# Layer norm statistics from a row-wise load of x, mask and maximum in one instruction, and three fewer zero products at the head of a four-block transformer kernel

## Chip, cores and metric

The program runs on the 8 cores of one Trainium2 chip, each core with its own batch entry and the same weights. No core talks to another. The metric is device time in microseconds (us) of the slowest core; lower is better. The kernel before takes 150.71 us, the median of 3 runs (150.58 to 150.88).

## What is computed

Each core has x (128 rows, 256 features), a context (128 rows, 256 features) and a mask over the context rows. Cut to what matters:

```python
x = x + tanh(g_xattn[0]) * xattn0(layernorm(x), ctx, mask)   # softmax(x ctx^T / 16, masked) ctx
x = x + tanh(g_ffn[0])   * moe0(layernorm(x))                # 8 experts, width 1024, top 2, gelu
x = x + tanh(g_xattn[1]) * xattn1(layernorm(x), ctx)         # sigmoid attention over features
x = x + tanh(g_ffn[1])   * moe1(layernorm(x))                # 64 experts, width 176, top 6, silu, + shared
```

In the first block the scores are `layernorm(x) ctx^T / 16`; masked context rows count as -1e30, and a row with nothing unmasked reads zero. All is float32.

## The kernel before

Every expert is computed for every row, so all weights (some 41 MB for each core) are read once from memory. They come in units of 512 hidden columns: units 0 to 15 are the 8 experts of the first mixture, the rest the 64 experts of the second. A "pair" is one DMA of 1 MB: the up weights of unit v+1 and the down weights of unit v, in a ring of 12 slots. All pairs are issued on SP's queue, in order, with the small gate load, `sh_up_sb` and `sh_down_sb` (the shared expert's weights) between pairs 15 and 16.

**The head** (block 1) runs before the weights stream through TensorE. Two DMAs start it: `packed[:, X_T:CTX_T]`, x by feature, on SP's queue (semaphore `first_in`), and `packed[:, CTX_T:GATE1]`, context, mask and small operands, on ACT's queue (`second_in`). ACT's queue then issues `b2`. TensorE multiplies zeros (`keep_warm(WARM_START)`, L369), then by its program: mean over features (L373), x turned to rows through the identity into `ps_o[1]` (L377), scores (L383), the context's mean (L386), the context turned to rows (L389), a copy of the centred x into two banks (L394), x turned a second time to be accumulated on (L398), one more product of zeros (L399), the turn of `probs` (L401), the spread of a per-row factor over all partitions (L404), the read products (L408, L411), and then `up(0)` (L297). VectorE (DVE) subtracts the mean (L696), takes `bn_stats` and `bn_aggr` of the turned x (L602, L603), puts the unmasked scores into `masked` with `copy_predicated` (L702), takes the maximum (L703) and the factors. GpSimd (POOL) computes `rstd` by a power (L242) and `score_scale` (L254). ScalarE (ACT) does `ctx_low` (L525), `ctx_c` (L528) and then the exponential (L531), in that order.

**The units.** For each unit TensorE does `up` (16 matmul passes at L297), ACT the gelu (L504) and the upper half of the split of the down weights (L482), DVE the lower half (L608) and the split of the hidden values (L626, L618), and TensorE the down products (L323 to L325). `down0(v)` waits for both splits. DVE's work for unit 0 is preceded by `shift0()` (L632 to L634), the router's shift.

**Between the mixtures.** When the last down product of mixture 1 is done, DVE adds expert 7 (`add_expert(E0 - 1)`, L669). On DVE's queue `lower_shared()` (L613) stands ahead of it, and that waits for ACT's `upper_shared()` (L487), which waits for the load of `sh_down_sb`. ACT then does `upper_weights(FIRST1)` (L482), which waits for pair 16, before its half of `xn` (L552), which TensorE's second product at L440 needs:

```python
add_expert(E0 - 2)
lower_shared()
add_expert(E0 - 1)
```

Of the kernel before, what the change touches and what calls it, by code (L numbers as in the profile page):

```python
# [20 lines left out]
NEG = -1e30  # L21

LEAST_MAX, LEAST_SUM = -1e29, 1e-30
# [24 lines left out]
GATE1 = B1 + FIRST1 * CHUNKS  # L48
PACK = GATE1 + KD * E1

WARM_START, WARM_SOFTMAX0, WARM_NORM2 = 8, 1, 2

ROUTE_STEP, TURN_STEP, B2_STEP = 1, 4, 6
# [14 lines left out]
def split_in(v):  # L69

    return range(split_by(v), min(split_by(v + 1), FIRST1 if v < FIRST1 else UNITS))
# [12 lines left out]
    return v + 1 if v < FIRST1 else v + 3  # L84

def flamingo_kernel(nc, pack, b2, w_first, w_pairs, w_last, w_sh_up, w_sh_down, out):
    with ExitStack() as stack:
        def sb(name, shape, dt=F32):
            return stack.enter_context(nc.sbuf_tensor(name, shape, dt))  # L90

        def sem(name):
            return stack.enter_context(nc.semaphore(name))

        packed = sb("packed", [P, PACK])
        x_in_t = packed[:, X_T:CTX_T].rearrange("p (k s) -> p k s", k=KD)
        ctx_t = packed[:, CTX_T:MASK].rearrange("p (k m) -> p k m", k=KD)
        mask_sb = packed[:, MASK:GAINS].bitcast(U8)
        ctx_tg = sb("ctx_tg", [P, KD, S])
        ctx_rows = sb("ctx_rows", [P, D])  # L100
# [6 lines left out]
        xs = x_rows[:]  # L107
# [8 lines left out]
        ctx_c = sb("ctx_c", [P, D])  # L116
        ctx_low = sb("ctx_low", [P, 1])
# [3 lines left out]
        ident = sb("ident", [P, P])  # L121
# [5 lines left out]
        stats = sb("stats", [P, 9])  # L127
        mean_var = sb("mean_var", [P, 2])
        rstd = sb("rstd", [P, 1])

        masked = sb("masked", [P, S + 1])
        zeros = nc.const_aps.tensor(0.0, (P, P), F32)

        probs = sb("probs", [P, S + 1])
        probs_t = sb("probs_t", [P, S])
        probs_g = sb("probs_g", [P, S])
# [2 lines left out]
        neg_max = sb("neg_max", [P, 1])  # L139
        row_sum = sb("row_sum", [P, 1])  # L140
        row_inv = sb("row_inv", [P, 1])
        row_gain = sb("row_gain", [P, 1])
        row_gate = sb("row_gate", [P, 1])
        score1 = sb("score1", [P, KD, D])

# [23 lines left out]
        def bank(name):  # L169
# [15 lines left out]
        rows_turned, ctx_turned, ctx_rows_ready, gain_ready, gain_spread, probs_g_ready = (  # L185
            sem(n) for n in ("rows_turned", "ctx_turned", "ctx_rows_ready", "gain_ready", "gain_spread", "probs_g_ready"))
# [75 lines left out]
        def _(pe):  # L262
            def keep_warm(times):
                for _ in range(times):
                    nc.tensor.matmul(ps_up[2][:, 0:P], zeros, zeros, start=True, stop=True)  # L265
# [106 lines left out]
            for k in range(KD):  # L372
                m = nc.tensor.matmul(ps_a[:, 0:S], mean_of[:], x_in_t[:, k, :], start=k == 0, stop=k == KD - 1)  # L373
            m.then_inc(mean_done, 1)

            for k in range(KD):
                m = nc.tensor.matmul(ps_o[1][:, k * P:(k + 1) * P], x_in_t[:, k, :], ident[:], start=k == 0,  # L377
                                     stop=k == KD - 1)
            m.then_inc(rows_turned, 1)
            pe.wait_ge(second_in, 16)  # L380
            pe.wait_ge(xc_ready, 1)
            for k in range(KD):
# [9 lines left out]

            for k in range(KD):
                nc.tensor.matmul(ps_up[k][:, 0:S], ident[:], xc_t[:, k, :], start=True, stop=False)  # L394

            pe.wait_ge(var_ready, 1)
            for k in range(KD):
                nc.tensor.matmul(ps_o[1][:, k * P:(k + 1) * P], x_in_t[:, k, :], ident[:], start=k == 0, stop=False)  # L398
            keep_warm(WARM_SOFTMAX0)  # L399
            pe.wait_ge(probs_ready, 1)  # L400
            nc.tensor.transpose(ps_b[:, 0:S], probs[:, 0:S], ident[:]).then_inc(probs_turned, 1)  # L401
            pe.wait_ge(gain_ready, 1)
            pe.wait_ge(ctx_low_ready, 1)
            nc.tensor.transpose(ps_m[:, 0:S], row_gain[:].broadcast_to([P, P]), ident[:]).then_inc(gain_spread, 1)  # L404
            pe.wait_ge(probs_g_ready, 1)
            pe.wait_ge(ctx_c_ready, 1)
            for k in range(KD):
# [69 lines left out]
        def _(act):  # L477
# [29 lines left out]
            def silu(at, task, chunks):  # L507
# [4 lines left out]
                if at == SHARED_PLACE:  # L512
# [3 lines left out]
                                     ).then_inc(act_done, 1)  # L516

            act.dma_start(packed[:, CTX_T:GATE1], pack[:, CTX_T:GATE1]).then_inc(second_in, 16)
            act.dma_start(b2_sb[:], b2).then_inc(b2_in, 16)
            nc.scalar.preload_act_table(ACT.Exp)  # L520
            act.wait_ge(second_in, 16)
# [1 line left out]

            act.wait_ge(ctx_mean_done, 1)
            nc.scalar.activation(ctx_low[:], ps_m[:, 0:1], ACT.Copy, scale=-1.0).then_inc(ctx_low_ready, 1)  # L525
            act.wait_ge(ctx_low_ready, 1)
            act.wait_ge(ctx_turned, 1)
            nc.scalar.activation(ctx_c[:], ps_a[:, 0:D], ACT.Identity, bias=ctx_low[:]).then_inc(ctx_c_ready, 1)  # L528
            act.wait_ge(max_ready, 1)
            act.wait_ge(scale_ready, 1)  # L530
            nc.scalar.activation(probs[:, 0:S], masked[:, 0:S], ACT.Exp, bias=neg_max[:], scale=score_scale[:]  # L531
                                 ).then_inc(probs_ready, 1)
            act.wait_ge(probs_turned, 1)
            nc.scalar.activation(probs_t[:], ps_b[:, 0:S], ACT.Copy).then_inc(probs_t_ready, 1)
            for k in range(KD):
# [52 lines left out]
        def _(dve):  # L588
            count = [0]

            def link(ins):

                count[0] += 1
                ins.then_inc(vec, 1)
                dve.wait_ge(vec, count[0])

            def count_in(ins):
                count[0] += 1
                ins.then_inc(vec, 1)
# [22 lines left out]
            def split_hidden0(v):  # L622
                dve.wait_ge(act_done, v + 1)
                if v >= HID_SLOTS:
                    dve.wait_ge(down_done, v - HID_SLOTS + 1)
                link(nc.vector.tensor_copy(hid_hi[:, v % HID_SLOTS], hid[:, v % 2]))  # L626
                lower_hidden(v, CHUNKS)

            def shift0():
                dve.wait_ge(logits_done, 1)  # L630
                dve.wait_ge(rstd_ready, 2)
                link(nc.vector.scalar_tensor_tensor(logits[:], ps_m[:, 0:E0], rstd[:], gate_b, ALU.mult, ALU.add))  # L632
                link(nc.vector.tensor_reduce(row_max[:], logits[:], AX_X, ALU.max))
                nc.vector.tensor_scalar(shifted[:], logits[:], row_max[:], None, ALU.subtract  # L634
                                        ).then_inc(shifted_ready, 1)
# [51 lines left out]
            nc.vector.memset(masked[:, 0:S], NEG)  # L687
            nc.vector.memset(masked[:, S:S + 1], LEAST_MAX)
# [6 lines left out]
            dve.wait_ge(mean_done, 1)  # L695
            nc.vector.tensor_tensor(xc_t[:], x_in_t, ps_a[:, 0:S].unsqueeze(1).broadcast_to([P, KD, S]), ALU.subtract  # L696
                                    ).then_inc(xc_ready, 1)
            dve.wait_ge(rows_turned, 1)
            statistics(ps_o[1][:, 0:D])
            dve.wait_ge(second_in, 16)  # L700
            dve.wait_ge(score0_done, 1)
            link(nc.vector.copy_predicated(masked[:, 0:S], mask_sb, ps_o[0][:, 0:S]))  # L702
            link(nc.vector.tensor_reduce(row_max[:], masked[:], AX_X, ALU.max))  # L703
            dve.wait_ge(rstd_ready, 1)
            nc.vector.scalar_tensor_tensor(neg_max[:], row_max[:], -float(D) ** -0.5, rstd[:], ALU.mult, ALU.mult
                                           ).then_inc(max_ready, 1)

            dve.wait_ge(gains_ready, 1)
            count_in(nc.vector.tensor_scalar(row_gate[:], row_max[:], LEAST_MAX, tanh_g[:, 0:1], ALU.is_gt, ALU.mult))
            dve.wait_ge(ctx_c_ready, 1)  # L710
            nc.vector.tensor_copy(ctx_rows[:], ps_a[:, 0:D]).then_inc(ctx_rows_ready, 1)
            dve.wait_ge(probs_ready, 1)
            link(nc.vector.tensor_reduce(row_sum[:], probs[:], AX_X, ALU.add))
            link(nc.vector.reciprocal(row_inv[:], row_sum[:]))
            nc.vector.tensor_tensor(row_gain[:], row_inv[:], row_gate[:], ALU.mult).then_inc(gain_ready, 1)

            dve.wait_ge(probs_t_ready, 1)
            dve.wait_ge(gain_spread, 1)  # L720
            nc.vector.tensor_tensor(probs_g[:], probs_t[:], ps_m[:, 0:S], ALU.mult).then_inc(probs_g_ready, 1)
            dve.wait_ge(read0_done, 1)
            statistics(ps_o[1][:, 0:D])
            count_in(nc.vector.tensor_copy(xs, ps_o[1][:, 0:D]))
# [7 lines left out]
                                    rstd_on_all[:].unsqueeze(1).broadcast_to([P, CHUNKS, S]), ALU.mult  # L732
                                    ).then_inc(normal_ready, 1)
            lower_weights(0)
            shift0()
            for v in range(FIRST1):
                split_hidden0(v)
                for u in split_in(v):
                    lower_weights(u)
                if v == ROUTE_STEP:  # L740
                    route0()
                if v == B2_STEP:
                    dve.wait_ge(b2_done, 1)
# [140 lines left out]
```

## Time and profile before

| What | Value |
|---|---|
| Profiled execution, its own time | 150.43 us |
| Span of its slowest core | 148.6 us |
| Spans of the 8 cores | 147.9 to 148.6 us |
| TensorE busy | 143.0 us, 96% of the span |
| DVE, ACT, POOL busy | 111.3, 92.6, 5.1 us |
| Read from memory | 41.42 MB, 280 GB/s over the span |

The time of an execution is its span and about 1.8 us around it. The span is told from each core's first instruction. Times in the trace are from that start; "start us, us" in a row are the start and the duration.
### The profile page before, as it was taken

Reading aid. Unit: us, or ns where it says so; the run is one execution under the profiler, and the core shown is the slowest. Engines: PE = TensorE matmul, PEld = TensorE weight load, DVE = VectorE, ACT = ScalarE, POOL = GpSimd, SP = SyncE. Lnnn points to the kernel's source line nnn. Section 1 sums busy time; section 2 is a strip of 40 time slices with the busy share of each in tenths; the row PEclk is TensorE's granted clock in tenths of the full one; section 3 lists DMA queues with packets and bytes.
Section 4 is the critical chain, followed back from the end, with each engine's and each line's share of the span. In section 5 each row is a group of like instructions: output and inputs, shape, how many; then the busy total and the mean of one; then the engine's idle time right before and its main releaser. Section 6 shows DMA issues by size and latency. Waiting matters only on the chain.

```text
span 148.6 us, 2934 instructions; the slowest of 8 cores (147.9 to 148.6 us)
## 1 busy us (share of the span) xinstructions
PE 143.0 (96%) x1110; PEld 136.3 (92%) x1110; DVE 111.3 (75%) x197; ACT 92.6 (62%) x169; POOL 5.1 (3%) x15
## 2 busy tenths in 40 slices
PE   7979999999999999979999999999999999999992
PEld 8869999989999999977999999999999999999992
DVE  0447999878898687867689987776777776777762
ACT  3147966656767768387659876556666556666330
POOL 2101400000000000010100000000000000000000
PEclk9999999999999999999999999999999999999999
DMA  3999999999999999999999999999999999300001
GB/s 116 241 289 322 331 342 326 326 333 353 342 324 368 326 327 333 335 346 351 329 342 349 337 337 326 309 340 337 309 329 355 335 331 352 149 0 0 4 0 35
DMA packets 6509, 41.74 MB, mean 281 GB/s; under 512 B 728, under 2 KB 1248, under 8 KB 1760
## 3 DMA queue, kind: packets, MB, share of 16 engines
q1 hardware_dynamic: 6336, 41.36, 83.7%
q10 hardware_dynamic: 160, 0.20, 0.4%
q8 instruction: 9, 0.15, 0.4%
q14 instruction: 4, 0.03, 0.1%
HBM read 41.42 MB, written 0.13 MB: 280 GB/s over the span
## 4 chain that ended last, share of the span: by engine, by line
PE 70%; DMA 19%; SPq 5%; DVE 2%; ACT 1%; issue 1%; DVEq 0%; ACTq 0%
PE ps_up L297 34%; DMA sh_down_sb<-in_w_sh_down 19%; PE ps_o L334 14%; PE ps_o L336 7%; PE ps_up L265 3%; SPq L229 2%; SPq L230 2%; PE ps_up L309 2%; PE ps_o L323 1%; PE ps_o L325 1%; PE ps_o L324 1%; SPq L221 1%; PE ps_up L357 1%; DVE sh_split L613 1%; PE ps_m L453 1%
## 5 line engine op out<-in xcount | busy, mean ns | idle before, releaser
L297 PE MATMUL ps_up<-xt,weights_sb 128*128 128x128 f32 x592 | 71.8, 275 | 0.0
L297 PEld LDWEIGHTS ps_up<-xt,weights_sb 128*128 128x128 f32 x592 | 69.1, 192 | 0.9
L608 DVE TENSOR_TENSOR split<-weights_sb,split 128x1024 fp32r<-128x1024 f32 x38 | 46.3, 1220 | 1.4 <-ACT split L482 1.1
L482 ACT ACTIVATE split<-weights_sb 128x1024 fp32r<-128x1024 f32 x38 | 40.0, 1057 | 3.1 <-DMA weights_sb<-in_w_pairs 3.1
L334 PE MATMUL ps_o<-split,hid_hi 128*128 128x512 f32 x84 | 32.0, 415 | 0.0
L618 DVE TENSOR_TENSOR hid_lo<-hid,hid_hi 128x512 fp32r<-128x512 f32 (+1 forms) x38 | 26.0, 685 | 1.0 <-ACT hid_hi L492 0.5
L515 ACT ACTIVATE act_sb<-ps_up 128x512 f32<-128x512 f32 x21 | 12.5, 596 | 19.3 <-PE ps_up L297 19.3
L504 ACT ACTIVATE hid<-ps_up,packed 128x128 f32<-128x128 f32 x60 | 17.1, 370 | 11.2 <-PE ps_up L297 11.2
L679 DVE TENSOR_TENSOR hid<-act_sb,comb_t 128x512 f32<-128x512 f32 x21 | 14.5, 692 | 12.8 <-ACT act_sb L515 12.8
L336 PE MATMUL ps_o<-split,hid_lo 128*128 128x256 f32 x84 | 23.5, 280 | 0.0
L323 PE MATMUL ps_o<-split,hid_hi 128*128 128x256 f32 x68 | 20.4, 300 | 0.0
L324 PE MATMUL ps_o<-split,hid_hi 128*128 128x256 f32 x68 | 19.2, 283 | 0.0
L325 PE MATMUL ps_o<-split,hid_lo 128*128 128x256 f32 x68 | 19.2, 283 | 0.0
L334 PEld LDWEIGHTS ps_o<-split,hid_hi 128*128 128x128 f32 x84 | 15.8, 189 | 2.9
L336 PEld LDWEIGHTS ps_o<-split,hid_lo 128*128 128x128 f32 x84 | 15.9, 190 | 0.0
L492 ACT ACTIVATE hid_hi<-hid 128x512 fp32r<-128x512 f32 (+1 forms) x22 | 13.6, 616 | 3.0 <-DVE hid L790 1.7
L323 PEld LDWEIGHTS ps_o<-split,hid_hi 128*128 128x128 f32 x68 | 13.0, 191 | 0.5 <-issue 0.3
L324 PEld LDWEIGHTS ps_o<-split,hid_hi 128*128 128x128 f32 x68 | 13.0, 191 | 0.0
L325 PEld LDWEIGHTS ps_o<-split,hid_lo 128*128 128x128 f32 x68 | 13.0, 191 | 0.0
L626 DVE CAST hid_hi<-hid 128x512 fp32r<-128x512 f32 x16 | 6.8, 425 | 5.1 <-ACT hid L504 3.0
L265 PE MATMUL ps_up<-const-float32-0.0 128*128 128x128 f32 x22 | 4.8, 387 | 0.8 <-PEq L876 0.8
L265 PEld LDWEIGHTS ps_up<-const-float32-0.0 128*128 128x128 f32 x22 | 4.3, 292 | 0.7 <-issue 0.7
(152 smaller groups left out, 85.6 us busy)
## 6 DMA issues: line engine op xcount, KB each, us to landing
weights_sb<-in_w_pairs SPq DMA_DIRECT2D x37, 1024.0 KB, 27.8
sh_up_sb<-in_w_sh_up SPq DMA_DIRECT2D x1, 768.0 KB, 29.2
weights_sb<-in_w_first SPq DMA_DIRECT2D x1, 512.0 KB, 6.0
weights_sb<-in_w_last SPq DMA_DIRECT2D x1, 512.0 KB, 23.5
sh_down_sb<-in_w_sh_down SPq DMA_DIRECT2D x1, 384.0 KB, 28.4
packed<-in_pack ACTq DMA_DIRECT2D x1, 190.0 KB, 3.6
packed<-in_pack SPq DMA_DIRECT2D x1, 128.0 KB, 3.4
out_x<-x_rows SPq DMA_DIRECT2D x1, 128.0 KB, 1.7
```

The costliest lines, as they stand in the source:

```text
L297: m = nc.tensor.matmul(dst[:, c * S:(c + 1) * S], up_of(v)[:, k, c * P:(c + 1) * P], (xr_t if v == 0 else xt)[:, k, :], start=k == 0, stop ...
L323: nc.tensor.matmul(dst, hi, weights[:, 0, cols], start=start and c == 0, stop=False)
L324: nc.tensor.matmul(dst, hi, weights[:, 1, cols], start=False, stop=False)
L325: m = nc.tensor.matmul(dst, lo, weights[:, 0, cols], start=False, stop=stop and c == CHUNKS - 1)
L334: nc.tensor.matmul(dst[:].rearrange("p (h d) -> p h d", h=2), hi, weights[:, :, cols], start=start and c == 0, stop=False)
L336: m = nc.tensor.matmul(dst[:, D:2 * D], lo, weights[:, 0, cols], start=False, stop=stop and c == chunks - 1)
L482: nc.scalar.activation(split[:, v % SPLIT_SLOTS, 0, :], down_of(v), ACT.Copy).then_inc(w_hi, 1)
L492: nc.scalar.activation(hid_hi[:, at % HID_SLOTS, 0:chunks, :], hid[:, at % 2, 0:chunks, :], ACT.Copy).then_inc(hid_hi_done, 1)
L504: m = nc.scalar.activation(hid[:, v % 2, c, :], src, ACT.Gelu_apprx_tanh, bias=packed[:, col:col + 1])
L608: nc.vector.tensor_tensor(split[:, slot, 1, :], down_of(v), split[:, slot, 0, :].bitcast(F32), ALU.subtract).then_inc(w_lo, 1)
L618: nc.vector.tensor_tensor(hid_lo[:, slot, 0:chunks, :], hid[:, at % 2, 0:chunks, :], hid_hi[:, slot, 0:chunks, :].bitcast(F32), ALU.subtra ...
L679: nc.vector.tensor_tensor(hid[:, at % 2], act_sb[:, at % 2], comb1_t[:].unsqueeze(1).broadcast_to([P, CHUNKS, S]), ALU.mult).then_inc(scal ...
```

## The change

- `WARM_START` is 6 in place of 8, and the product of zeros before the softmax is gone.
- x is loaded a second time, by rows (128 x 256 float32), into `x_rows` on ACT's queue, after the context and before `b2`; the first statistics read it there. The turn of x for the statistics (L377) is gone.
- `masked` is set to 0 where unmasked, by a `copy_predicated` from zeros ahead of the statistics; one `tensor_tensor_reduce` then adds the scores and takes the maximum (from `LEAST_MAX` on), in place of `copy_predicated` and `tensor_reduce`.
- The exponential stands ahead of `ctx_c` on ACT's queue, and `ctx_c` reads `ctx_rows` (SBUF), not the bank; DVE's copy to `ctx_rows` waits for the turn alone.
- The factor that is spread is 1/sum; the gate is multiplied in by the `scalar_tensor_tensor` that makes `probs_g`. The product `row_gain` is gone.
- x's second turn (L398) is issued after the spread (L404).
- `shift0()` is done after `split_hidden0(0)`.

```diff
-WARM_START, WARM_SOFTMAX0, WARM_NORM2 = 8, 1, 2
+WARM_START, WARM_NORM2 = 6, 2
...
-            for k in range(KD):
-                m = nc.tensor.matmul(ps_o[1][:, k * P:(k + 1) * P], x_in_t[:, k, :], ident[:], start=k == 0,
-                                     stop=k == KD - 1)
-            m.then_inc(rows_turned, 1)
...
-            pe.wait_ge(var_ready, 1)
-            for k in range(KD):
-                nc.tensor.matmul(ps_o[1][:, k * P:(k + 1) * P], x_in_t[:, k, :], ident[:], start=k == 0, stop=False)
-            keep_warm(WARM_SOFTMAX0)
             pe.wait_ge(probs_ready, 1)
             nc.tensor.transpose(ps_b[:, 0:S], probs[:, 0:S], ident[:]).then_inc(probs_turned, 1)
-            pe.wait_ge(gain_ready, 1)
+            pe.wait_ge(inv_ready, 1)
             pe.wait_ge(ctx_low_ready, 1)
-            nc.tensor.transpose(ps_m[:, 0:S], row_gain[:].broadcast_to([P, P]), ident[:]).then_inc(gain_spread, 1)
+            nc.tensor.transpose(ps_m[:, 0:S], row_inv[:].broadcast_to([P, P]), ident[:]).then_inc(inv_spread, 1)
+            pe.wait_ge(var_ready, 1)
+            for k in range(KD):
+                nc.tensor.matmul(ps_o[1][:, k * P:(k + 1) * P], x_in_t[:, k, :], ident[:], start=k == 0, stop=False)
...
             act.dma_start(packed[:, CTX_T:GATE1], pack[:, CTX_T:GATE1]).then_inc(second_in, 16)
+            act.dma_start(xs, x_by_rows).then_inc(x_in, 16)
             act.dma_start(b2_sb[:], b2).then_inc(b2_in, 16)
...
-            act.wait_ge(ctx_low_ready, 1)
-            act.wait_ge(ctx_turned, 1)
-            nc.scalar.activation(ctx_c[:], ps_a[:, 0:D], ACT.Identity, bias=ctx_low[:]).then_inc(ctx_c_ready, 1)
             act.wait_ge(max_ready, 1)
             act.wait_ge(scale_ready, 1)
             nc.scalar.activation(probs[:, 0:S], masked[:, 0:S], ACT.Exp, bias=neg_max[:], scale=score_scale[:]
                                  ).then_inc(probs_ready, 1)
+            act.wait_ge(ctx_low_ready, 1)
+            act.wait_ge(ctx_rows_ready, 1)
+            nc.scalar.activation(ctx_c[:], ctx_rows[:], ACT.Identity, bias=ctx_low[:]).then_inc(ctx_c_ready, 1)
...
-            dve.wait_ge(rows_turned, 1)
-            statistics(ps_o[1][:, 0:D])
             dve.wait_ge(second_in, 16)
+            count_in(nc.vector.copy_predicated(masked[:], mask_sb, zeros))
+            dve.wait_ge(x_in, 16)
+            statistics(xs)
             dve.wait_ge(score0_done, 1)
-            link(nc.vector.copy_predicated(masked[:, 0:S], mask_sb, ps_o[0][:, 0:S]))
-            link(nc.vector.tensor_reduce(row_max[:], masked[:], AX_X, ALU.max))
+            link(nc.vector.tensor_tensor_reduce(masked[:], ps_o[0][:, 0:S], masked[:], 1.0, LEAST_MAX, ALU.add, ALU.max,
+                                                row_max[:]))
...
-            dve.wait_ge(ctx_c_ready, 1)
+            dve.wait_ge(ctx_turned, 1)
             nc.vector.tensor_copy(ctx_rows[:], ps_a[:, 0:D]).then_inc(ctx_rows_ready, 1)
             dve.wait_ge(probs_ready, 1)
             link(nc.vector.tensor_reduce(row_sum[:], probs[:], AX_X, ALU.add))
-            link(nc.vector.reciprocal(row_inv[:], row_sum[:]))
-            nc.vector.tensor_tensor(row_gain[:], row_inv[:], row_gate[:], ALU.mult).then_inc(gain_ready, 1)
+            nc.vector.reciprocal(row_inv[:], row_sum[:]).then_inc(inv_ready, 1)
...
-            nc.vector.tensor_tensor(probs_g[:], probs_t[:], ps_m[:, 0:S], ALU.mult).then_inc(probs_g_ready, 1)
+            nc.vector.scalar_tensor_tensor(probs_g[:], probs_t[:], row_gate[:], ps_m[:, 0:S], ALU.mult, ALU.mult
+                                           ).then_inc(probs_g_ready, 1)
...
             lower_weights(0)
-            shift0()
             for v in range(FIRST1):
                 split_hidden0(v)
+                if v == 0:
+                    shift0()
```

## Rows read from the trace of the kernel before

**Rows 1.** Spans of the cores, and mean granted TensorE clock.

```profile
core 0: 148.6 us, clock 1.000
core 1: 148.0 us, clock 0.999
...
core 5: 148.6 us, clock 1.000
```

**Rows 2.** Timeline of core 5, head, TensorE: start, duration, engine, line, operation.

```profile
0.76 3.75 PE L265 MATMUL ps_up<-const-float32-0.0 128*128 128x128 f32 x16 [0.76 <-PEq L876]
4.30 1.06 PE L373 MATMUL ps_a<-packed,mean_of 128*128 128x128 f32 x4
5.16 1.06 PE L377 MATMUL ps_o<-ident,packed 128*128 128x128 f32 x4
6.08 0.88 PE L383 MATMUL ps_o<-packed,xc_t 128*128 128x128 f32 x4
...
10.35 0.71 PE L408 MATMUL ps_up<-probs_g,ctx_c 128*128 128x128 f32 x4 [0.45 <-DVE probs_g L721]
```

**Rows 3.** The same of core 1.

```profile
4.31 0.65 PE L373 MATMUL ps_a<-packed,mean_of 128*128 128x128 f32 x4
...
9.74 0.71 PE L408 MATMUL ps_up<-probs_g,ctx_c 128*128 128x128 f32 x4 [0.45 <-DVE probs_g L721]
```

**Rows 4.** DMA issues of core 5: KB, us from issue to landing.

```profile
weights_sb<-in_w_first SPq DMA_DIRECT2D x1, 512.0 KB, 6.3
packed<-in_pack ACTq DMA_DIRECT2D x1, 190.0 KB, 3.4
packed<-in_pack SPq DMA_DIRECT2D x1, 128.0 KB, 3.2
```

**Rows 5.** Timeline of core 5, head, the other engines.

```profile
5.51 0.42 DVE L696 TENSOR_TENSOR xc_t<-packed,ps_a 128x256 f32<-128x256 f32 x1 [4.39 <-PE ps_a L373]
...
6.26 0.43 DVE L602 BATCH_NORM_STATS2 stats<-ps_o 128x6 f32<-128x256 f32 x1 [0.33 <-PE ps_o L377]
...
7.06 0.30 DVE L702 COPY_PREDICATED masked<-packed,ps_o 128x128 f32<-128x128 uint8 x1
7.07 0.55 POOL L242 TENSOR_TENSOR rstd<-mean_var,minus_half 128x1 f32<-128x1 f32 x1 [5.39 <-DVE mean_var L603]
...
7.95 0.47 ACT L528 ACTIVATE ctx_c<-ps_a,ctx_low 128x256 f32<-128x256 f32 x1 [0.45 <-PE ps_a L389]
...
8.32 0.48 ACT L531 ACTIVATE probs<-masked,neg_max,score_scale 128x128 f32<-128x128 f32 x1
...
9.36 0.16 DVE L715 TENSOR_TENSOR row_gain<-row_inv,row_gate 128x1 f32<-128x1 f32 x1
```

**Rows 6.** Timeline of core 5, the first down product and what it waits for.

```profile
15.80 0.22 DVE L632 SCALAR_TENSOR_TENSOR logits<-ps_m,rstd,packed 128x8 f32<-128x8 f32 x1
...
16.39 0.42 DVE L626 CAST hid_hi<-hid 128x512 fp32r<-128x512 f32 x1
...
16.84 0.69 DVE L618 TENSOR_TENSOR hid_lo<-hid,hid_hi 128x512 fp32r<-128x512 f32 x1
16.86 0.64 PEld L297 LDWEIGHTS ps_up<-xt,weights_sb 128*128 128x128 f32 x5
17.65 0.19 PEld L323 LDWEIGHTS ps_o<-split,hid_hi 128*128 128x128 f32 x1
```

**Rows 7.** Timeline of core 0 between the mixtures.

```profile
63.30 0.85 ACT L487 ACTIVATE sh_split<-sh_down_sb 128x768 fp32r<-128x768 f32 x1 [1.58 <-DMA sh_down_sb<-in_w_sh_down]
...
65.12 0.48 DVE L669 SCALAR_TENSOR_TENSOR x_rows<-ps_o,comb,x_rows 128x256 f32<-128x256 f32 x1
```

**Rows 8.** The same of core 1.

```profile
65.28 1.06 ACT L482 ACTIVATE split<-weights_sb 128x1024 fp32r<-128x1024 f32 x1 [1.62 <-DMA weights_sb<-in_w_pairs]
...
67.29 0.59 PE L440 MATMUL ps_b<-ctx_rows,xn 128*128 128x256 f32 x2
```

**Rows 9.** Stretches of core 0: length, TensorE clock, DMA share, GB/s.

```profile
20.00:30.00 10.00, 1.00 1.00 333
```

More of the change, by code:

```diff
@@ L84, in ups_through, with flamingo_kernel @@
     return v + 1 if v < FIRST1 else v + 3
-def flamingo_kernel(nc, pack, b2, w_first, w_pairs, w_last, w_sh_up, w_sh_down, out):
+def flamingo_kernel(nc, pack, x_by_rows, b2, w_first, w_pairs, w_last, w_sh_up, w_sh_down, out):
     with ExitStack() as stack:
@@ L129, in flamingo_kernel @@
         rstd = sb("rstd", [P, 1])
-        masked = sb("masked", [P, S + 1])
+        masked = sb("masked", [P, S])
         zeros = nc.const_aps.tensor(0.0, (P, P), F32)
@@ L141, in flamingo_kernel @@
         row_inv = sb("row_inv", [P, 1])
-        row_gain = sb("row_gain", [P, 1])
         row_gate = sb("row_gate", [P, 1])
@@ L184, in flamingo_kernel @@
         xn_ready = [sem(f"xn_ready{k}") for k in range(KD)]
-        rows_turned, ctx_turned, ctx_rows_ready, gain_ready, gain_spread, probs_g_ready = (
-            sem(n) for n in ("rows_turned", "ctx_turned", "ctx_rows_ready", "gain_ready", "gain_spread", "probs_g_ready"))
+        x_in, ctx_turned, ctx_rows_ready, inv_ready, inv_spread, probs_g_ready = (
+            sem(n) for n in ("x_in", "ctx_turned", "ctx_rows_ready", "inv_ready", "inv_spread", "probs_g_ready"))
         x_turned, x_kept, mean_spread, rstd_spread = (
@@ L394, in _ @@
                 nc.tensor.matmul(ps_up[k][:, 0:S], ident[:], xc_t[:, k, :], start=True, stop=False)
+            pe.wait_ge(probs_ready, 1)
+            nc.tensor.transpose(ps_b[:, 0:S], probs[:, 0:S], ident[:]).then_inc(probs_turned, 1)
+            pe.wait_ge(inv_ready, 1)
+            pe.wait_ge(ctx_low_ready, 1)
+            nc.tensor.transpose(ps_m[:, 0:S], row_inv[:].broadcast_to([P, P]), ident[:]).then_inc(inv_spread, 1)
             pe.wait_ge(var_ready, 1)
@@ L398, in _ @@
                 nc.tensor.matmul(ps_o[1][:, k * P:(k + 1) * P], x_in_t[:, k, :], ident[:], start=k == 0, stop=False)
-            keep_warm(WARM_SOFTMAX0)
-            pe.wait_ge(probs_ready, 1)
-            nc.tensor.transpose(ps_b[:, 0:S], probs[:, 0:S], ident[:]).then_inc(probs_turned, 1)
-            pe.wait_ge(gain_ready, 1)
-            pe.wait_ge(ctx_low_ready, 1)
-            nc.tensor.transpose(ps_m[:, 0:S], row_gain[:].broadcast_to([P, P]), ident[:]).then_inc(gain_spread, 1)
             pe.wait_ge(probs_g_ready, 1)
@@ L685, in lower_hidden1 @@
                 lower_hidden(at, chunks)
-            nc.vector.memset(masked[:, 0:S], NEG)
-            nc.vector.memset(masked[:, S:S + 1], LEAST_MAX)
+            nc.vector.memset(masked[:], NEG)
             nc.vector.memset(probs[:, S:S + 1], LEAST_SUM)
@@ L713, in _ @@
             link(nc.vector.tensor_reduce(row_sum[:], probs[:], AX_X, ALU.add))
-            link(nc.vector.reciprocal(row_inv[:], row_sum[:]))
-            nc.vector.tensor_tensor(row_gain[:], row_inv[:], row_gate[:], ALU.mult).then_inc(gain_ready, 1)
+            nc.vector.reciprocal(row_inv[:], row_sum[:]).then_inc(inv_ready, 1)
             dve.wait_ge(probs_t_ready, 1)
-            dve.wait_ge(gain_spread, 1)
-            nc.vector.tensor_tensor(probs_g[:], probs_t[:], ps_m[:, 0:S], ALU.mult).then_inc(probs_g_ready, 1)
+            dve.wait_ge(inv_spread, 1)
+            nc.vector.scalar_tensor_tensor(probs_g[:], probs_t[:], row_gate[:], ps_m[:, 0:S], ALU.mult, ALU.mult
+                                           ).then_inc(probs_g_ready, 1)
             dve.wait_ge(read0_done, 1)
@@ L869 @@
         own = {
+            "x_by_rows": x,
             "pack": np.concatenate([by_feature(x.T), by_feature(ctx.T), mask, on_all(gains),
@@ L879 @@
     out = nc.dram_tensor("out_x", (S, D), F32, kind="ExternalOutput").ap()
-    flamingo_kernel(nc, args["in_pack"], args["in_b2"], args["in_w_first"], args["in_w_pairs"], args["in_w_last"],
+    flamingo_kernel(nc, args["in_pack"], args["in_x_by_rows"], args["in_b2"], args["in_w_first"], args["in_w_pairs"], args["in_w_last"],
                     args["in_w_sh_up"], args["in_w_sh_down"], out)
```

## Prediction, made before the changed kernel was run

> **What bounds the kernel now.** I read the page first: TensorE is busy 96% of the span, and the chain that ended last is nearly all TensorE, from the first up products to the last down products, at a constant pace. Then the spans of the cores [rows 1]. Cores 0 and 5 take 148.6 us, core 1 takes 148.0. The timeline of the head shows where they part: the first read product (L408) is at 10.35 on core 5 and at 9.74 on core 1 [rows 2, 3], so what follows takes 138.25 and 138.26. What the head gives back reaches the end, as long as nothing else fixes it.
>
> Something else does, on core 0, and the timeline between the mixtures shows it. ACT waited 1.58 us for the load of `sh_down_sb` before L487; DVE's half of that split stands ahead of the last expert's addition (L669), which starts 65.12 - 63.30 = 1.82 after L487 [rows 7]. On core 1 pair 16 came late too: ACT waited 1.62 before L482 [rows 8]. The stretches of the timeline say why: the DMA engines are at share 1.00 and 333 GB/s [rows 9]; the eight-microsecond stretches up to 72 us read 0.97 to 1.03 everywhere. So up to the second mixture there are two clocks: the head's, and that of the loads, which run without a pause from 2 us on whatever the head does. The change speeds up the first and puts 128 KB in front of the second.
>
> **Zeros and start.** The zeros run from 0.76 at 4.30 - 0.76 = 3.54 for 16 passes, 0.22 each [rows 2]. Twelve end at 3.4. x by feature lands 3.2 after its issue at 0.73, so 3.93 [rows 4]; the mean can start at about 4.07 instead of 4.30: gain 0.23. TensorE idles 0.6 before it.
>
> **Turn and xc.** The mean's passes cost the 0.2 of the zeros on core 5, and those of the same line take 0.65 for four on core 1 against 1.06 [rows 2, 3]: level 1.2 GHz against 2.4 GHz, although the clock column prints 1.00. DVE's `xc_t` starts 1.21 after the mean (5.51 - 4.30), so at 5.28, and ends at 5.70 [rows 2, 5]. The turn (5.16 to 6.0) lay beside that: alone it gives nothing, it leaves TensorE idle for 0.6 to 0.9.
>
> **Statistics and x_in.** `copy_predicated` costs 0.30 [rows 5] and ends at 6.03. x by rows is issued where `b2` was, at 1.16. The trace has no such load, so bounds: as the 190 KB on the same queue, 3.4 after issue, 4.6; as the 512 KB issued at the same time on SP, 6.3 after, 7.5 [rows 4]. I take 6.0, the middle. ACT's extra issue lies in the wait for the context (until 4.1) and costs nothing. The Trainium skill, page "DMA: Bandwidth & Descriptors", section on queues, rings and completion order, says that an engine takes the rings it has work for in turn. By that rule the new load shares from the start with the SP queue, and the sum by either would be the same, as 6.0 is also when DVE is free.
>
> Statistics at 6.1 instead of 6.26; `rstd` starts 0.81 later, 6.91 instead of 7.07, `score_scale` ends 0.86 after that, and the exponential starts at 7.83 [rows 5]. The maximum: the scores start 0.57 after `xc_t` (6.08 - 5.51), so at 5.85, and are read 0.98 later [rows 2, 5], 6.85. No row shows the fused instruction: bounds 0.30 (one pass over 128 columns, as L702) and 0.60 (two); I take 0.35, nearest to the one pass that it makes. It ends at 7.2, or 7.45, ahead of `rstd` at 7.46 either way: cost and gain hidden by `rstd`. Before, the exponential also stood behind `ctx_c` (7.95, 0.47) and started at 8.32 [rows 5]. Moved behind, `ctx_c` ends at 8.8, ahead of the copy of the turned `probs`. Gain so far 8.32 - 7.83 = 0.49.
>
> **Softmax to read.** `row_gain` (9.36, 0.16 and its hand-over) is gone: 0.20 [rows 5]. `probs_g` with two factors I price as before (a gain is excluded, up to 0.1 more is possible). x's second turn, 0.45 at the fast level, lies between the spread and `probs_g`, where TensorE idled 0.45 [rows 2]; at the slow level it is 0.9 and would be late by 0.4. L408 moves from 10.35 to 9.66.
>
> **shift0.** Its three instructions hold DVE from 15.80 to 16.39; `hid_lo` follows at 16.84, ending at 17.53, and the first down product loads at 17.65 [rows 6]. The five up loads from 16.86 at 0.11 each would let it start at 17.43: a stall of 0.22, which goes, as gelu's end allows `hid_hi` 0.26 earlier. The router's shift is then 1.4 later; its power on POOL takes 1.75, ending near 19.8, before DVE is free for `route0` at 20: nothing. Queued behind it are `hid_hi` and `lower_weights` of unit 1, 0.4 later, needed only at 20.6.
>
> **Sum, head.** Core 5: 0.69 + 0.22 = 0.91, so a limit of 147.7. The early cores have less to gain, as their statistics now wait for x_in, and meet the same limit.
>
> **Sum, loads.** 128 x 256 x 4 bytes are 0.131 MB; at 333 GB/s that is 0.39 us [rows 9], for everything behind it. Below nothing is excluded, as no DMA engine has a free share. Core 0: L487 at 63.69, L669 at 65.51, 0.39 later, a limit of 149.0. Core 1: L482 at 65.67 and `xn` ready for TensorE at 65.67 + 1.13 + 0.47 = 67.27, where the product at L440 started at 67.29 [rows 8]. So core 1 stays at 148.0 whatever its head gains. These two are the ends of the load limit, since the trace shows one execution and which core's loads are late, and how much, is chance. I take the middle, 148.5. Head 147.7, loads 148.5: the loads set the end, 0.1 under 148.6. Against the profiled execution's own 150.43 (1.83 around the span) that is 150.3; the median is 0.28 above the profiled one, so I forecast 150.6 us, likeliest range 150.4 to 150.9. A measurement tells from no change what is over 0.2%, 0.30 us.
>
> **Rivals.**
> (a) The load limit is that of core 1, and core 0 was a single case: 148.0 + 1.83 + 0.28 = 150.1. For it: seven of eight cores have L669 free of the wait for `sh_down_sb`. Against: the three timed runs lie 0.15 to 0.45 above the profiled one, which late loads would explain. 0.31.
> (b) The other side, slower: the loads on some core are as late as on core 0 here in most runs. It decides once the latest core's L487 starts after 63.3; then each of the 0.39 is paid: 149.0, 151.1 with the offset. 0.16.
> (c) The faster level comes later. On core 5 TensorE worked without a gap from 0.76, and passes were still slow at 6.08 [rows 2]; now it idles twice, some 1.3 in all. If the whole softmax runs slow, scores, mean, turn and copy end near 9.1, L408 is at 10.4 again, and only shift0's 0.22 is left: head limit 148.4, 150.5. If `up(0)` is slow as well, its 12 passes cost 1.3 more, 151.8. 0.10, mostly the first. The Trainium skill, "TensorE: Matmul & The Clock Gate", Part 1, has it that throttled is the default and sustained activity releases it; by that rule the gaps speak against this change.
> (d) x by rows lands late. Each 0.1 after 6.0 costs the head 0.1: at 6.9 its limit is 148.6, as before. At 7.5, the upper bound, the statistics start at 7.6, L408 is at 11.2, the limit is 149.2 and the time 151.3. 0.05.
>
> **Chances.** Forecast 0.38. Faster: all of (a) and a little of the forecast, 0.34. Slower: all of (b), 0.04 of (c), 0.02 of (d), 0.01 of the forecast, 0.23. Same: 0.43. The range reaches to (a) and (b), 150.1 to 151.1; under 2 in 10 is left out.
>
> **What would show it.** After: the mean at 4.07 or earlier, passes at 0.11 or 0.22; statistics at 6.1; exponential at 7.8; L408 at 9.7 on the late cores; L323 right behind the up passes. Then L487 and L482 with longer waits for DMA on more cores, and spans that no longer follow the head. The prediction is wrong if the loads land no later, if spans follow L408 one for one, or if passes are still slow at 10.

## The result, and the profile after

The changed kernel takes 153.86 us (153.71 to 154.32, 4 runs) against 150.69 us (150.58 to 150.88) of the kernel before on the same chip: a ratio of 1.0224 [1.0209, 1.0239], slower by 3.2 us. The forecast was 150.6, the range ended at 151.1. Every ratio here leaves out executions in which one die's cores show a lower clock than the other's, or which took over 1.5% more than the fastest of the same kernel.

The spans of the cores come first. Their columns are those of [rows 1].

```profile
core 4: 150.0 us, clock 1.000
core 5: 150.4 us, clock 0.999
core 6: 151.5 us, clock 1.000
```

Core by core the spans are 1.7 to 3.6 us longer than before (147.9 to 148.6 there), so this is no single late core. The profiled execution itself took 153.94. Core 6 ended last. This is its chain, in order of time (start, length, what):

```profile
1.18 6.84 DMA x_rows<-in_x_by_rows
13.97 2.56 PE ps_up L295 x12
17.45 3.67 PE ps_up L295 x32
```

The chain now begins with the new load, 1.18 + 6.84 = 8.02. The DMA issues of the same core (KB, us from issue to landing) answer [rows 4]:

```profile
weights_sb<-in_w_first SPq DMA_DIRECT2D x1, 512.0 KB, 6.7
packed<-in_pack ACTq DMA_DIRECT2D x1, 190.0 KB, 3.2
packed<-in_pack SPq DMA_DIRECT2D x1, 128.0 KB, 3.0
x_rows<-in_x_by_rows ACTq DMA_DIRECT2D x1, 128.0 KB, 6.8
```

The 128 KB take as long as the 512 KB issued beside them, and twice as long as the 190 KB issued just ahead. Over the eight cores they land 6.4 to 7.3 after issue, so at 7.6 to 8.5. DVE's and ACT's timelines of the head of core 6 answer [rows 5]:

```profile
5.18 0.42 DVE L688 TENSOR_TENSOR xc_t<-packed,ps_a 128x256 f32<-128x256 f32 x1 [4.07 <-PE ps_a L371]
...
8.04 0.43 DVE L595 BATCH_NORM_STATS2 stats<-x_rows 128x6 f32<-128x256 f32 x1 [2.17 <-DMA x_rows<-in_x_by_rows]
...
8.62 0.25 DVE L696 CUSTOM_DVE_ANT_0 masked<-ps_o,masked 128x128 f32<-128x128 f32 x1
8.79 0.08 DVE L696 DVE_READ_ACCUMULATOR2_ANT row_max<- 128x1 f32 x1
```
```profile
9.83 0.49 ACT L521 ACTIVATE probs<-masked,neg_max,score_scale 128x128 f32<-128x128 f32 x1 [2.03 <-POOL score_scale L252]
```

DVE is free for the statistics at 5.87 and waits 2.17 for the load. The exponential starts at 9.83, against 8.32 before. TensorE's timeline, same core, answers [rows 2]:

```profile
0.76 2.90 PE L263 MATMUL ps_up<-const-float32-0.0 128*128 128x128 f32 x12 [0.76 <-PEq L873]
3.84 1.19 PE L371 MATMUL ps_a<-packed,mean_of 128*128 128x128 f32 x4 [0.18 <-DMA packed<-in_pack]
5.75 1.20 PE L376 MATMUL ps_o<-packed,xc_t 128*128 128x128 f32 x4 [0.71 <-DVE xc_t L688]
...
10.37 0.48 PE L389 MATMUL ps_b<-ident,probs 128*128 128x128 f32 x1 [0.87 <-ACT probs L521]
...
12.02 1.10 PE L400 MATMUL ps_up<-probs_g,ctx_c 128*128 128x128 f32 x4
12.91 1.06 PE L403 MATMUL ps_o<-ctx_rows,probs_g 128*128 128x256 f32 x2
13.76 2.77 PE L295 MATMUL ps_up<-xr_t,weights_sb 128*128 128x128 f32 x12
```

Two things are to be seen. TensorE is idle for 0.18, then 0.71, then 0.87. And every group still has the durations of the slow level: 1.10 for the four passes of the read product, where [rows 2] has 0.71, and 2.77 for the twelve of `up(0)`. Six of the eight cores rise to 2.4 GHz only between 13 and 16.4 us, where every core of the kernel before had risen by 7.1. Core 0 shows the second form of the same loss:

```profile
10.30 0.33 PE L389 MATMUL ps_b<-ident,probs 128*128 128x128 f32 x1 [2.66 <-ACT probs L521]
10.82 0.32 PE L392 MATMUL ps_m<-ident,row_inv 128*128 128x128 f32 x1 [0.19 <-DVE row_inv L708]
10.98 0.74 PE L396 MATMUL ps_o<-ident,packed 128*128 128x128 f32 x4
11.67 1.22 PE L400 MATMUL ps_up<-probs_g,ctx_c 128*128 128x128 f32 x4
12.68 1.06 PE L403 MATMUL ps_o<-ctx_rows,probs_g 128*128 128x256 f32 x2
13.54 2.08 PE L295 MATMUL ps_up<-xr_t,weights_sb 128*128 128x128 f32 x12
```

Here the passes were fast by 5 us. TensorE then idled 2.66 for the exponential, and from L396 on they are slow again; core 2 did the same after 3.18 idle. The clock column, in stretches of core 0 and then of core 6 (columns of [rows 9]), shows the one and not the other:

```profile
12.00:14.00 2.00, 0.50 1.02 344
```
```profile
12.00:14.00 2.00, 1.00 1.01 328
```

Both cores have passes of 0.22 there. The column shows half speed for the core that fell back, and 1.00 for the one that had not risen yet, so the first rise is read from durations. A fall also lowers the mean clock of the whole span, to 0.989 on cores 0 and 2 here, and so can be counted in executions without a trace: 11 of the 32 cores of the four executions show 0.989 or less.

On core 6 the read product is 1.67 later than on core 5 in [rows 2]. The read products themselves run slowly, so `up(0)` starts 2.43 later (13.76 against 11.33), and it takes 1.23 longer than 1.54. The first down product of core 6 after, then of core 5 before:

```profile
20.88 0.36 PE L321 MATMUL ps_o<-split,hid_hi 128*128 128x256 f32 x1
```
```profile
17.68 0.35 PE L323 MATMUL ps_o<-split,hid_hi 128*128 128x256 f32 x1
```

It is 3.20 later, and the span is 2.9 longer: the head's delay reaches the end but for 0.3. Past 17 us no `split` on any core shows a wait for a load, as [rows 7, 8] had. The head alone sets the end.

### The profile page after: what moved, and what is told of

Same layout as the page of the kernel before. It is cut to its first block, busy times and chain, and to the rows that moved or that the text cites. A ratio compares the mean times of both kernels' runs of the same rounds, so it can differ in the third digit from the quotient of the medians.

```text
span 151.5 us, 2913 instructions; the slowest of 8 cores (150.0 to 151.5 us)
## 1 busy us (share of the span) xinstructions
PE 145.5 (96%) x1100; PEld 138.7 (92%) x1100; DVE 110.6 (73%) x196; ACT 91.8 (61%) x169; POOL 5.1 (3%) x15
## 3 DMA queue, kind: packets, MB, share of 16 engines
q1 hardware_dynamic: 6336, 41.36, 81.6%
## 4 chain that ended last, share of the span: by engine, by line
PE 91%; DMA 5%; DVE 1%; POOL 1%; issue 1%; ACT 0%; ACTq 0%; DVEq 0%; POOLq 0%
PE ps_up L295 46%; PE ps_o L332 13%; PE ps_o L334 7%; PE ps_o L321 5%; PE ps_o L322 5%; PE ps_o L323 5%; DMA x_rows<-in_x_by_rows 5%; PE ps_up L307 2%; PE ps_up L355 1%; PE ps_up L400 1%; PE ps_m L445 1%; PE ps_o L396 1%; PE ps_o L403 1%; PE ps_m L422 0%; PE ps_a L415 0%
## 5 line engine op out<-in xcount | busy, mean ns | idle before, releaser
L240 POOL TENSOR_TENSOR rstd<-mean_var,minus_half 128x1 f32<-128x1 f32 x4 | 2.2, 558 | 63.7 <-DVE mean_var L596 63.7
L263 PE MATMUL ps_up<-const-float32-0.0 128*128 128x128 f32 x16 | 3.5, 393 | 0.8 <-PEq L873 0.8
```

## The experiments

The cause has three parts that come together: TensorE's gaps before the scores, the late landing, and the long wait for the exponential that the landing makes. "The level" is TensorE's, 1.2 or 2.4 GHz. **Theory G** holds that the gaps and waits cost through the level and the landing costs on its own. Its rival (theory L in the expectations) is that the landing is the whole loss. The kernels ran in four groups (1 to 4, 5 to 8, 9 to 11, and 12), each beside the kernel before on the same chip; ratios are to it. It took 150.52, 150.60, 150.56 and, on the last chip, 151.44.

**1. The turn restored for the statistics, no load by rows.** The rest of the change is kept, six products of zeros included.

```
-            act.dma_start(xs, x_by_rows).then_inc(x_in, 16)
+            for k in range(KD):
+                m = nc.tensor.matmul(ps_o[1][:, k * P:(k + 1) * P], x_in_t[:, k, :], ident[:], ...)
+            m.then_inc(x_in, 1)
```

> The changed kernel with x's turn on TensorE restored for the first statistics and without the second load of x; six zero products, the fused maximum and all moves kept. Theory L (the load that lands at 7.9 to 8.5 us sets the head): the statistics start near 6.1 again, the read products (L400 of the changed kernel) near 9.7, and the time is 149.9 to 150.4 us. Theory G (TensorE's gaps before 6 us keep its passes at the slow level until 13 to 16 us, whatever the load does): the turn closes one of two gaps, so some cores still do up(0) with passes of 0.22 us; the read products start near 10.4 and the slowest core ends 1 us or more above theory L, at 151 or more.

Measured 151.69 us, 1.0075 [1.0058, 1.0092]. Two thirds of the loss are gone. The cores split in two, as TensorE's timelines of cores 7 and 5 show:

```profile
3.52 1.06 PE L371 MATMUL ps_a<-packed,mean_of 128*128 128x128 f32 x4
4.41 0.61 PE L374 MATMUL ps_o<-ident,packed 128*128 128x128 f32 x4
5.29 0.68 PE L380 MATMUL ps_o<-packed,xc_t 128*128 128x128 f32 x4 [0.26 <-DVE xc_t L691]
```
```profile
5.21 1.20 PE L371 MATMUL ps_a<-packed,mean_of 128*128 128x128 f32 x4 [1.54 <-DMA packed<-in_pack]
...
11.20 1.06 PE L400 MATMUL ps_o<-ident,packed 128*128 128x128 f32 x4
12.05 0.82 PE L404 MATMUL ps_up<-probs_g,ctx_c 128*128 128x128 f32 x4
```

Core 7 waited less than 0.1 for the pack, core 5 waited 1.54. The three cores whose gap was 0.67 or more (1, 2, 5) stayed slow until 12 to 13, with spans of 149.4 to 149.9. The five with at most 0.41 were fast by 6.5, with spans of 146.8 to 147.6. So fewer zeros at the start cost even with the turn in place.

**2. After, with the gaps at the start and at the softmax filled by zeros** (`WARM_START` 8, and 8 products before L389). The gap for `xc_t` stays.

> The changed kernel with 8 zero products at the start in place of 6, and 8 more (16 passes) between the copies of xc and the turn of probs, where TensorE waits for the exponential. The late load is kept. Theory L: the head stays as late as the load makes it, the exponential at 9.3 to 9.8 us, and only what runs at the slow level comes back: the time is 151.8 to 152.6 us. Theory G: the level is the greater part, and the time is 151.5 or less, with passes of 0.11 us in up(0) on every core.

Measured 153.57 us, 1.0189 [1.0154, 1.0224]: above what either theory gave. It does not separate the causes. Core 0 was slow when it reached the filling, which then took 3.58 in place of 1.95 and pushed the read product to 14.06 (span 151.7). On the four cores that were fast the read product stood at 11.63 to 11.86 and the spans at 149.3 to 149.6, a first size for the landing alone.

**3. x by rows on SP's queue ahead of the weights**, six products of zeros.

```
+            sp.dma_start(xs, x_by_rows).then_inc(x_in, 16)
             sp.dma_start(up_of(0)...
```

> The changed kernel with the load of x by rows issued on SP's queue right behind x by feature and ahead of all weights. Theory L: it lands by 5 us, the statistics start when DVE is free (5.9 to 6.1 us), the read products start at 9.7, and the time is 149.9 to 150.5 us. Theory G: TensorE still idles before the mean and during xc, and the time is 151 or more, with passes of 0.22 us in up(0) on some cores.

Measured 151.60 us, 1.0074 [1.0057, 1.0090]. It lands 3.2 to 4.3 after issue, before anybody waits for it: place in the order decides the landing, not size. What is left is as large as in experiment 1. Four cores (0, 1, 3, 5) were slow past 10.

**4. The load alone**: the kernel before, with `x_by_rows` loaded on ACT's queue into a tile that nobody reads.

> The kernel before with x by rows loaded in addition on ACT's queue, ahead of b2, into a tile that nobody reads; ACT waits for it only after the first mixture. The forecast's load limit: 128 KB at 333 GB/s put every later load back by 0.39 us, and the time rises by 0.1 to 0.4 us, to 150.8 to 151.1. Rival: the bytes cost nothing at the end, 150.6 to 150.8, since the loads bind on one core in one execution only.

Measured 150.85 us, 1.0022 [1.0007, 1.0037]: +0.33 us (0.1 to 0.6 by the interval), where the forecast had 0.39 for everything behind the load.

**5. Six products of zeros alone**: the kernel before with `WARM_START, WARM_SOFTMAX0 = 6, 0`.

> The kernel before with 6 zero products at the start in place of 8 and none before the softmax, nothing else: the gap before the mean alone, 0.2 to 0.9 us by when x by feature lands. Theory G: some core gets the fast level later, and the time is 150.8 to 151.6 us. Rival: the mean starts earlier and nothing is lost, 150.1 to 150.5 us.

The ratio is 1.0053 [1.0032, 1.0075], +0.8 us. It leaves out four of the twelve executions, of 153.59 to 154.44 us, for their length alone: in each the latest core took 151.7 to 152.0 and shows a clock of 1.00, as a late rise does. With them the median is 151.72, +1.1 us, so 0.8 is a lower figure for the price. The profile is of the one of 154.44. In it cores 0, 1 and 7 had gaps of 0.58, 0.80 and 0.81 before the mean and were slow until about 12 or later. The others had at most 0.43 and were fast by 6, and kept the level without the product at the softmax.

**6. `shift0` moved alone**, in the kernel before.

> The kernel before with shift0 after the first unit's hidden split, nothing else. The forecast's term: the stall of 0.22 us ahead of the first down product goes, and the time falls by 0.2 us, 150.2 to 150.4 us. Rival: the loads or the router take it back, 150.5 us or more.

The ratio is 0.9989 [0.9971, 1.0007], -0.17 us: not told from nothing by the time. Weight loads of core 7 before, then in this kernel, show the stall itself:

```profile
13.84 3.65 PEld L297 LDWEIGHTS ps_up<-xt,weights_sb 128*128 128x128 f32 x32
17.64 0.19 PEld L323 LDWEIGHTS ps_o<-split,hid_hi 128*128 128x128 f32 x1
```
```profile
15.86 1.20 PEld L297 LDWEIGHTS ps_up<-xt,weights_sb 128*128 128x128 f32 x10
16.98 0.19 PEld L323 LDWEIGHTS ps_o<-split,hid_hi 128*128 128x128 f32 x1
```

The first down product was loaded 0.15 after the up loads' end (13.84 + 3.65 = 17.49), and is now loaded 0.08 ahead of it: 0.23, the size forecast.

**7. The turn restored, and eight products of zeros.** All other parts of the change are kept, and no gap of over 0.4 is left.

> As e1_turn (no second load of x, x turned on TensorE for the statistics), with 8 zero products at the start again: both gaps of TensorE ahead of the scores are closed, and the fused maximum, the order on ACT, the 1/sum spread, x's later turn and the later shift0 are kept. Theory G (the gaps keep the passes slow): every core reads no later than the kernel before, the read products start at 9.3 to 9.9 us, and the time is 149.7 to 150.2 us, below the kernel before. Rival: the moves themselves cost or gain nothing, and the time is that of the kernel before, 150.3 to 150.7 us.

The ratio is 0.9961 [0.9946, 0.9976]: faster than both kernels. It differs from experiment 1 by two products of zeros, and that is worth 1.0075 - 0.9961, 1.1%. On none of the 80 cores of its ten executions in that ratio is the mean clock 0.989 or less. Core 5 of it:

```profile
7.88 0.50 ACT L524 ACTIVATE probs<-masked,neg_max,score_scale 128x128 f32<-128x128 f32 x1 [0.57 <-POOL score_scale L252]
...
9.79 0.71 PE L404 MATMUL ps_up<-probs_g,ctx_c 128*128 128x128 f32 x4
```

The prediction's head had the exponential at 7.83 and this product at 9.66. The spans are 147.2 to 148.1. In the slowest core's chain the loads of pairs now hold 23%.

**8. The load by rows early, and eight products of zeros.** Only the gap for `xc_t` is left.

> As e3_early (x by rows loaded on SP's queue ahead of the weights, no turn for the statistics), with 8 zero products: only the gap during xc is left, about 0.7 us. Theory G with both gaps at work: some core still gets the fast level late, after 9 us, and the time is 150.8 to 151.6 us. Rival: only the gap before the mean matters; the time is 149.9 to 150.5 us.

The ratio is 1.0056 [1.0033, 1.0080]. TensorE idled 0.71 before the scores on every core. Cores 0 and 3 came out of it slow and stayed so, core 0 until past 12.8, core 3 until about 10. The other six ran the scores fast, three of them (4, 6, 7) right behind a mean that had still been slow. Nothing in the rows tells beforehand which core stays slow, and the slowest core sets the time.

**9. After, with 8 zeros at the start and 2 where the turn stood.** The late load is kept.

```
             m.then_inc(mean_done, 1)
+            keep_warm(2)
             pe.wait_ge(second_in, 16)
```

> The kernel after, with 8 zero products at the start and two more right behind the mean's products, where the turn of x stood; x by rows is still loaded on ACT's queue behind the second pack. Nothing that a statistics consumer waits for is changed. Theory G (TensorE's level and the landing are two separate losses): with no idle time ahead of the scores the fast level comes by 5 to 7 us on every core, and what is left is the late landing alone, 7.6 to 8.3 us, so the read products stand at 11.6 to 11.9 on every core, the spans at 149.2 to 149.7, the time at 151.6 to 152.2, 0.7 to 1.0% over before. Rival 1 (the idle 2 to 3 us for the exponential drops the level again, as on cores 0 and 2 of after): the up products run at the slow level and the time is 153 or more. Rival 2 (the late landing is the whole loss): the time stays at 153.5 to 154.

Measured 153.16 us, 1.0173 [1.0152, 1.0194]: rival 1's 153 or more, not G's 151.6 to 152.2. All cores were fast by 7.1, so what is left is behind that. Cores 1 and 2 of the same execution, TensorE:

```profile
10.63 0.33 PE L390 MATMUL ps_b<-ident,probs 128*128 128x128 f32 x1 [2.58 <-ACT probs L522]
...
11.31 0.61 PE L397 MATMUL ps_o<-ident,packed 128*128 128x128 f32 x4
11.99 1.22 PE L401 MATMUL ps_up<-probs_g,ctx_c 128*128 128x128 f32 x4
13.01 1.06 PE L404 MATMUL ps_o<-ctx_rows,probs_g 128*128 128x256 f32 x2
13.86 2.23 PE L295 MATMUL ps_up<-xr_t,weights_sb 128*128 128x128 f32 x12
```
```profile
10.15 0.33 PE L390 MATMUL ps_b<-ident,probs 128*128 128x128 f32 x1 [1.97 <-ACT probs L522]
...
11.52 0.71 PE L401 MATMUL ps_up<-probs_g,ctx_c 128*128 128x128 f32 x4
12.06 0.60 PE L404 MATMUL ps_o<-ctx_rows,probs_g 128*128 128x256 f32 x2
12.50 1.54 PE L295 MATMUL ps_up<-xr_t,weights_sb 128*128 128x128 f32 x12
```

Core 1 idled 2.58 for the exponential, fell back, and took 151.0, 139.0 of it from the read product on. Core 2 idled 1.97, kept the level, and took 149.3, 137.8 of it from there: the fall cost 1.2 us. Six of eight fell, after 1.50 to 2.58 idle; cores 2 and 5 did not, after 1.97 and 2.21. The length of the wait alone does not tell which core falls. The same six cores show a mean clock of 0.989 or less, and over the four executions of this kernel 25 of 32 cores do.

**10. The early load, with 8 + 2 zeros.**

> The same 8 + 2 zero products, and x by rows loaded on SP's queue ahead of the weights. It differs from the kernel with the turn restored and 8 zeros (150.06 us, 0.996 of before) only in where the statistics' x comes from. If the gap behind the mean was what made the early load with 8 zeros slower than before (1.0056), this one loses that: statistics start at 4.5 to 5.5 as with the turn, fast level by 5 to 7 us on all cores, and only the load's price stays, 0.3 to 0.4 us: 150.3 to 150.6, ratio 0.998 to 1.000. Rival (the early load delays the weights' first parts or the pair loads by itself): 151 or more.

The ratio is 1.0004 [0.9983, 1.0024]. Experiment 8's gap for `xc_t` cost the difference, 0.5%. Against experiment 7, which has the same cover, the load by rows costs 0.4%: even early and off the path, it pays for the bytes, and the turn that it saves was free. The profiled execution took 152.36 and is not in the ratio. Its head was fast on every core, but core 2 waited 2.81 for `sh_down_sb` between the mixtures, and TensorE lost the level there:

```profile
66.18 1.12 PE L424 MATMUL ps_m<-x_rows,ident 128*128 128x256 f32 x2 [2.04 <-DVE x_rows L663]
```

The clock of that core from 66 to 68 us is 0.58, and its span is 150.5 where the others' end at 148.7. A late load can cost the level in the middle of the kernel too. It is the only one of 72 cores in nine executions with a mean clock of 0.989 or less.

**11. Experiment 7 with one product of zeros in the wait for the exponential.**

> The kernel with the turn restored and 8 zeros at the start, plus the one zero product ahead of the turn of the probabilities that the kernel before has at its softmax. If the wait for the exponential (about 1.5 us in the kernel without it) costs nothing, the time is that of the kernel without it, 150.0 to 150.2. If the level wavers there on some cores, it is 0.1 to 0.5 us better, 149.6 to 149.9. If the product delays the turn of the probabilities: up to 0.2 us worse.

Measured 149.96 us, 0.9973 [0.9955, 0.9991], not told from experiment 7. In experiment 7 that wait is 0.3 to 0.4, not the 1.5 that the expectation names, and no core fell.

**12. Experiment 9, with 8 more zeros in the wait for the exponential.**

> The kernel after with all three gaps of TensorE covered: 8 zero products at the start, two in place of the turn, 8 more in the wait for the exponential; x by rows still loaded on ACT's queue. It differs from the kernel with the early load and 8 + 2 zeros (1.0004 of before) in where the load stands and the filling of the wait that this makes. Theory G: with the level fast from 5 to 7 us to the end on every core, only the late landing is left; the read products stand at 11.5 to 11.9, the up products of unit 0 at 12.5 to 12.9 and take 1.54 us on all cores, as on the two cores of the kernel with 8 + 2 zeros that kept the level (spans 149.3 and 149.4); spans 149.2 to 149.7, time 151.2 to 151.8, ratio 1.005 to 1.008. Rival (the landing delays more than the head, the pair loads for instance): ratio above 1.012. Rival (most of what is left was the level, and the late head is made up later against the loads' limit): ratio 1.000 to 1.003.

Measured 152.26 us against 151.44 for the kernel before: 1.0066 [1.0038, 1.0095], in theory G's ratio, though the time and part of the rows are above its ranges. In the profile all eight cores kept the level, `up(0)` took 1.54 on each, and the spans are 149.3 to 150.2. Over its twelve executions 3 of 96 cores show a mean clock of 0.989 or less, against 25 of 32 in experiment 9: filling the wait keeps the level. Core 5 has its read product at 11.11 and core 1 at 12.47, with x by rows landed at 7.4 and 8.8. This is the late head at the fast level, but not the landing alone: ACT waited 0.36 to 1.80 for `sh_down_sb` on every core, where after had no such wait. So the loads came later in this group, and the kernel before took 151.44 in it, 0.9 more than in the others.

Put in order, each step a difference of two ratios with an uncertainty of some 0.2 to 0.3%:

- head moves and `shift0` (experiment 7): -0.4%
- 128 KB more to load (10 against 7): +0.4%
- its late place in the queues (12 against 10): +0.6%
- the level lost in the wait for it (9 against 12): +1.1%
- the gaps ahead of the scores (after against 9): +0.5%

They sum to +2.2%, as they must. The third and the fourth step together, +1.7% (9 against 10), come from one group. How they divide does not: by the times themselves (150.58 for 10, 152.26 for 12, 153.16 for 9) it is 1.7 us for the late place and 0.9 for the level, 1.1% and 0.6%, and which is nearer hangs on what the later loads of the last group do to each kernel. The costs do not simply add in every order: with the loads no longer waited for, as in after, the 0.4% for the bytes lies inside the landing.

## Why the prediction was wrong

**What held.** With TensorE covered and x taken from the turn, not the load (experiment 7), the head came out as worked: exponential 0.05 later than forecast on core 5, the read product 0.13 later. The stall behind `shift0` went (0.23 against 0.22). The load's price is 0.33 against 0.39, and the loads take part in the bound once the head is early (23% of the slowest core's chain in experiment 7), as the sum had it. The fused maximum is cheaper than taken: on core 6 it starts at 8.62 and its second part ends at 8.87, 0.25 against 0.35, hidden by `rstd` as said.

**The step that failed first: "it leaves TensorE idle for 0.6 to 0.9", costed at nothing.** The idle time was seen, in the right place and size (0.71), and so was that before the mean (0.6 forecast, up to 0.47 in after's profile). [Rows 2] have core 5 still slow at 6.08 after working without a gap, so any idle time ahead of that is on the path of the rise. It was made rival (c), at 150.5 to 151.8 and a chance of 0.10. Experiment 5 makes the first gap worth at least 0.8 us by itself, and experiments 8 and 10 make the second worth 0.5%. The turn and the zeros were the cover, and their price had to be what happens without them. The Trainium skill, "TensorE: Matmul & The Clock Gate", Part 1, says that throttled is the default and sustained activity releases it; these rows agree, six of eight cores rising only at 13 to 16.

**The step that failed second: "I take 6.0".** It was the middle of 4.6 and 7.5, between which nothing in the trace chose; x landed at 7.6 to 8.5. Even the upper bound was too low: it took the landing of the 512 KB from one core of before (6.3 after issue), and over the eight cores of that trace it is 5.5 to 7.3. The bound by the latest of them, 8.5, would just have held the landing; rival (d)'s slope puts the time there at 152.3. In after the 512 KB take 6.2 to 7.1. Experiment 12 shows the pair: 7.1 and 7.2 after issue on core 0, 7.4 and 7.6 on core 1, 6.3 and 6.6 on core 2 (`w_first`, then x). The small load beside the large one ended 0.1 to 0.3 after it on every core of after and of experiments 4, 9 and 12. Each of the two is a load of 128 rows, 1 KB and 4 KB long. The packets of SP's queue (q1) and ACT's (q10) on core 6 after, and of ACT's on core 5 before (queue, packets, MB, share), say that rows count there:

```profile
q1 hardware_dynamic: 6336, 41.36, 81.6%
q10 hardware_dynamic: 304, 0.33, 0.8%
```
```profile
q10 hardware_dynamic: 160, 0.20, 0.4%
```

The 128 KB added 144 packets. SP's queue has 6336 for its 44 transfers of 64 KB to 1 MB, which is also 144 for each. So the two loads side by side have equally many packets, and the landings go by rows, not by bytes. The Trainium skill, "DMA: Bandwidth & Descriptors", on queues, rings and completion order, has an engine drain a packet of descriptors from one ring before it turns to the next; by that rule two loads with equally many end together whatever their bytes, and the landings agree. The forecast cited it and drew only that sharing starts at once, not when it ends. The trace was not followed packet by packet, so this reading is argued from landings and packet counts.

**What was missing altogether: (c) and (d) feed each other.** They were priced as separate rivals, (d) at 0.1 per 0.1 of lateness, (c) with the price of a slow `up(0)` right (1.3; 1.23 measured) and its chance wrong. A late load makes TensorE wait for the exponential, 1.5 to 3.2 us in after and experiment 9 on the cores that had risen, and the level is lost on most of them, 25 of 32 in experiment 9. That term, 0.6 to 1.1%, was in no rival and no bound.

**The order of the two limits.** The sum took the loads as the bound at 148.5. With the read product at 11.52 at the earliest (core 4), 1.9 after its forecast, the loads had slack everywhere, and the price of the bytes was paid in the landing instead.

Open: what makes core 1 fall and core 2 not in experiment 9; and what tells the two cores that stay slow behind a gap of 0.71 in experiment 8 from the three that rise in it.

## What to carry to other kernels

Work that looks free because it lies beside other work may be what brings the matrix engine to its fast level: before taking it out, read from the pass durations when the level rises, and price each gap ahead of that point at the slow durations up to the next rise. A small load that something on the path waits for should be issued ahead of the large ones, or not at all if the data is already on chip; here, issued beside a large one, it landed 0.1 to 0.3 us after the large load beside it. When two rivals share an engine, price them together too.

## What the runs showed of the hardware

The level was lost again in waits as short as 1.5 us (experiment 9, core 0), and not always in one of 2.21. Before the first rise, gaps of 0.58 and more ahead of the mean went with a rise at about 12 or later on all six cores that had one in the profiles of experiments 1 and 5; with 0.43 or less, on the other ten, the level was there by 6.5. The clock column reads 0.50 after a fall and 1.00 ahead of the first rise, at the same duration of a pass. The fused add-and-maximum over 128 columns shows as two records, 0.25 and 0.08 (the first 0.29 on core 5 of experiment 7). A masked copy of a constant tile took 0.35, the one from the scores' bank 0.30 [rows 5].
